# Smaller first loads in a new order, batch-norm powers in two pieces, and a new order of work at the start of an eight-core attention and expert kernel

## What was changed

The constants are packed in another order and loaded in three pieces instead of two; the first group's tokens come in two pieces instead of one; the first expert weights come ahead of the second group's turned tokens. The batch-norm power is taken for each layer by itself. The pair sums lose their second level on GpSimd, and VectorE sums twice the width. The products that centre W, W1, W3 and b3 are made in one place and copied together (b3 by itself). All four orders of stages are new, and two idle products (warm.2) stand ahead of the first expert product. The count of warm products goes from 9 to 11.

```diff
-for _name, _width in (("wt", P), ("w1", P), ("a", 1), ("bn", 5 * 2 * NE), ("w2", P), ("lng", P), ("lnb", P), ("b1", 1),
-                      ("b2", 1), ("wr", NE), ("br", NE), ("bo", P), ("w3t", P), ("b3", P)):
+for _name, _width in (("wt", P), ("a", 1), ("bn", 5 * 2 * NE), ("w1", P), ("w3t", P), ("b3", P), ("b1", 1), ("b2", 1),
+                      ("w2", P), ("lng", P), ("lnb", P), ("wr", NE), ("br", NE), ("bo", P)):
     PACK[_name] = slice(_at, _at + _width)
     _at += _width
 PACK_WIDTH = _at
 PACK_FIRST = PACK["a"].stop
+PACK_SECOND = PACK["w2"].stop
...
+            half = GB * P // 2
             sp.dma_start(packed[:, 0:PACK_FIRST], pack[:, 0:PACK_FIRST]).then_inc(s.w_landed, 16)
-            sp.dma_start(tok_in[0][:, 0:GB * P], tok[0][:, 0:GB * P]).then_inc(s.x0_landed, 16)
-            sp.dma_start(tok_in[0][:, GB * P:], tok[0][:, GB * P:]).then_inc(s.tok0_landed, 16)
-            sp.dma_start(packed[:, PACK_FIRST:], pack[:, PACK_FIRST:]).then_inc(s.pack_landed, 16)
-            sp.dma_start(xt[1][:, :], xt_in[0]).then_inc(s.xt1_landed, 16)
+            sp.dma_start(tok_in[0][:, 0:half], tok[0][:, 0:half]).then_inc(s.x0_landed, 16)
+            sp.dma_start(tok_in[0][:, half:2 * half], tok[0][:, half:2 * half]).then_inc(s.x0_rest_landed, 16)
+            sp.dma_start(tok_in[0][:, 2 * half:], tok[0][:, 2 * half:]).then_inc(s.tok0_landed, 16)
+            sp.dma_start(packed[:, PACK_FIRST:PACK_SECOND], pack[:, PACK_FIRST:PACK_SECOND]).then_inc(s.pack_landed, 16)
             sp.dma_start(tok_in[1][:, :], tok[1]).then_inc(s.tok1_landed, 16)
             sp.dma_start(flat(e1t), e1t_in).then_inc(s.e1_landed, 16)
+            sp.dma_start(xt[1][:, :], xt_in[0]).then_inc(s.xt1_landed, 16)
+            sp.dma_start(packed[:, PACK_SECOND:], pack[:, PACK_SECOND:]).then_inc(s.rows_landed, 16)
             sp.dma_start(flat(e2), e2_in).then_inc(s.e2_landed, 16)
...
                 if name == "wprep":
                     pe.wait_ge(s.wt_centred, 1)
                     pe.matmul(WA_PSUM, wt_c[:, :], a_col, start=True, stop=True).then_inc(s.wa_done, 1)
+                if name == "ends":
+
+                    pe.wait_ge(s.pack_landed, 16)
                     pe.wait_ge(s.centre_ready, 1)
                     pe.matmul(W_PSUM[:, 0:P], wt_c[:, :], centre[:, :], start=True, stop=True)
-                    pe.matmul(W_PSUM[:, P:2 * P], wt_c[:, :], w1, start=True, stop=True).then_inc(s.w_done, 1)
-                if name == "ends":
-
-                    pe.wait_ge(s.pack_landed, 16)
-                    pe.wait_ge(s.w_ready, 1)
-                    pe.matmul(W3_PSUM, w3t, centre[:, :], start=True, stop=True)
+                    pe.matmul(W_PSUM[:, P:2 * P], wt_c[:, :], w1, start=True, stop=True)
+                    pe.matmul(W_PSUM[:, 2 * P:3 * P], w3t, centre[:, :], start=True, stop=True)
                     pe.matmul(B3_PSUM, b3, centre[:, :], start=True, stop=True).then_inc(s.ends_done, 1)
                 if name == "x0_turn":
-                    pe.wait_ge(s.x0_landed, 16)
+                    pe.wait_ge(s.x0_landed if i == 0 else s.x0_rest_landed, 16)
                     pe.wait_ge(s.ident_ready, 1)
...
-                if name == "w_copy":
-                    act.wait_ge(s.w_done, 1)
-                    act.activation(w_ready_sb[:, :], W_PSUM, ACT.Copy).then_inc(s.w_ready, 1)
                 if name == "ends":
                     act.wait_ge(s.ends_done, 1)
-                    act.activation(w3_c[:, :], W3_PSUM, ACT.Copy).then_inc(s.w3_ready, 1)
+                    act.activation(w_ready_sb[:, :], W_PSUM, ACT.Copy).then_inc(s.w_ready, 1)
                     act.activation(b3_hi[:, :], B3_PSUM, ACT.Copy).then_inc(s.b3_hi_ready, 1)
...
                 if name == "sums1":
-                    dve.wait_ge(s.e1_fours, 1)
-                    dve.tensor_reduce(sums1[:, :], e1_pairs[:, :, 0:C // 2], AX, ALU.add).then_inc(s.e1_summed, 1)
+                    dve.wait_ge(s.e1_paired, 1)
+                    dve.tensor_reduce(sums1[:, :], e1_pairs[:, :, :], AX, ALU.add).then_inc(s.e1_summed, 1)
...
+                if name in ("bn1", "bn2"):
+                    l, t_ready = (0, s.t_ready) if name == "bn1" else (1, s.t2_ready)
+                    bn_rstd, s_ready, t_step = ((s.bn_rstd, s.s_ready, s.t_step), (s.bn_rstd2, s.s2_ready, s.t2_step))[l]
                     pool.wait_ge(s.bn_var, 1)
                     pool.wait_ge(s.consts_ready, 1)
-                    pool.tensor_tensor(rs_col[:, :, :], var_col[:, :, :], neg_half[:, :].rearrange("p (l e) -> p l e", l=2),
-                                       ALU.pow).then_inc(s.bn_rstd, 1)
-                if name == "bn2":
-                    pool.wait_ge(s.bn_rstd, 1)
-                    pool.tensor_tensor(s_col[:, :, :], g_col, rs_col[:, :, :], ALU.mult).then_inc(s.s_ready, 1)
-                    pool.wait_ge(s.s_ready, 1)
+                    pool.tensor_tensor(rs_col[:, l, :], var_col[:, l, :], neg_half[:, 0:NE], ALU.pow).then_inc(bn_rstd, 1)
+                    pool.wait_ge(bn_rstd, 1)
+                    pool.tensor_tensor(s_col[:, l, :], g_col[:, l, :], rs_col[:, l, :], ALU.mult).then_inc(s_ready, 1)
+                    pool.wait_ge(s_ready, 1)
                     pool.wait_ge(s.bn_step, 1)
-                    pool.tensor_tensor(t_col[:, :, :], t_col[:, :, :], s_col[:, :, :], ALU.mult).then_inc(s.t_step, 1)
-                    pool.wait_ge(s.t_step, 1)
-                    pool.tensor_tensor(t_col[:, :, :], t_col[:, :, :], be_col, ALU.add).then_inc(s.t_ready, 1)
+                    pool.tensor_tensor(t_col[:, l, :], t_col[:, l, :], s_col[:, l, :], ALU.mult).then_inc(t_step, 1)
+                    pool.wait_ge(t_step, 1)
+                    pool.tensor_tensor(t_col[:, l, :], t_col[:, l, :], be_col[:, l, :], ALU.add).then_inc(t_ready, 1)
...
                 if name == "e1_sum":
                     pool.wait_ge(s.e1_landed, 16)
                     pool.tensor_tensor(e1_pairs[:, :, :], e1t[:, :, 0:C], e1t[:, :, C:P], ALU.add).then_inc(s.e1_paired, 1)
-                    pool.wait_ge(s.e1_paired, 1)
-                    pool.tensor_tensor(e1_pairs[:, :, 0:C // 2], e1_pairs[:, :, 0:C // 2], e1_pairs[:, :, C // 2:C], ALU.add
-                                       ).then_inc(s.e1_fours, 1)
...
 PE_ORDER = order("""
-    warm.7 x0_turn.0 x0_turn.1 wprep fdot.0 fdot.1 warm.1 fdot.2 turn.0 ends turn.1 mix.0 mix.1 mlp1.0 mlp1.1 zmix.0
-    warm.1 mlp2.0 mlp2.1 zmlp.0 zmix.1 zmlp.1 fdot.3 fdot.4 turn.2 e1_turn.0 mix.2 e1_turn.1 mlp1.2 zmix.2 x_turn.0
-    x_turn.1 mlp2.2 L1.0 L1.1 zmlp.2 router.0 L1.2 L1.3 L2.0 rw_turn.0 L2.1 y_bias.0 route.0 L1.4 L1.5 x1_turn.0
...
+    warm.7 wprep x0_turn.0 x0_turn.1 fdot.0 fdot.1 ends warm.1 turn.0 turn.1 mix.0 mix.1 fdot.2 mlp1.0 mlp1.1 mlp2.0
+    mlp2.1 zmix.0 zmix.1 warm.1 zmlp.0 zmlp.1 fdot.3 turn.2 fdot.4 mix.2 e1_turn.0 e1_turn.1 mlp1.2 zmix.2 x_turn.0
+    x_turn.1 mlp2.2 warm.2 L1.0 L1.1 zmlp.2 router.0 L1.2 L2.0 rw_turn.0 L2.1 y_bias.0 route.0 x1_turn.0 L1.3 L1.4
...
 ACT_ORDER = order("""
-    xt0.0 xt0.1 wa_copy w_copy leaky.0 leaky.1 exp.0 leaky.2 exp.1 ends e1_abs.0 mix.0 mix.1 bn_abs e1_abs.1
-    leaky1.0 leaky1.1 leaky2.0 leaky2.1 exp.2 square.0 square.1 e1_fold.0 dots e1_fold.1 mix.2 e2_hi.0 e1_hi.0
-    e1_hi.1 leaky1.2 eo_hi.0 xt.0 xt.1 eo_hi.1 e2_hi.1 leaky2.2 h1.0 h1.1 feat.0 feat.1 square.2 ex.0 h1.2 exp.3
...
+    wa_copy xt0.0 xt0.1 leaky.0 leaky.1 exp.0 exp.1 ends e1_abs.0 e1_abs.1 mix.0 mix.1 bn_abs leaky1.0 leaky1.1
+    leaky.2 leaky2.0 leaky2.1 exp.2 square.0 square.1 e1_fold.0 dots e1_fold.1 mix.2 eo_hi.0 e1_hi.0 e1_hi.1 e2_hi.0
+    leaky1.2 xt.0 xt.1 exp.3 leaky2.2 feat.0 feat.1 h1.0 h1.1 e2_hi.1 eo_hi.1 ex.0 square.2 h1.2 rw_t.0 h2_relu.0
...
 DVE_ORDER = order("""
-    steady centre probs_zero w_centre stats_a.0 stats_a.1 mask weigh.0 weigh.1 probs.0 probs.1 pt.0 pt.1 stats_a.2
-    b3 sums1 weigh.2 stats_a.3 unit probs.2 gain.0 gain.1 x1.0 pt.2 stats_c.0 x1.1 stats_c.1 x1n.0 e1_lo.0 x1n.1
-    e1_lo.1 x_lo.0 x_lo.1 weigh.3 feat.0 feat.1 h1_lo.0 h1_lo.1 logit.0 gain.2 rw.0 spread.0 h1_lo.2 h1_lo.3 x1.2
...
+    steady probs_zero w_centre stats_a.0 stats_a.1 centre weigh.0 weigh.1 mask probs.0 probs.1 pt.0 pt.1 stats_a.2
+    sums1 b3 weigh.2 unit stats_a.3 probs.2 gain.0 gain.1 pt.2 x1.0 x1.1 stats_c.0 stats_c.1 weigh.3 x1n.0 x1n.1
+    e1_lo.0 e1_lo.1 x_lo.0 x_lo.1 feat.0 feat.1 stats_a.4 h1_lo.0 logit.0 h1_lo.1 rw.0 probs.3 spread.0 gain.2
...
 POOL_ORDER = order("""
-    consts rw_zero rstd_a.0 rstd_a.1 bn bn2 e1_sum rstd_a.2 size xb.0 e2_scale.0 scale1 rstd_b.0 rstd_b.1 e2_scale.1
-    rstd_c.0 rstd_c.1 rstd_a.3 e2_lo.0 e2_lo.1 eo_lo.0 eo_lo.1 rstd_b.2 xb.1 h2_lo.0 h2_lo.1 rstd_c.2 xb.2 xb.3
...
+    consts rw_zero rstd_a.0 rstd_a.1 bn bn1 e1_sum xb.0 rstd_a.2 size e2_scale.0 scale1 rstd_b.0 rstd_b.1 rstd_a.3
+    rstd_c.0 rstd_c.1 bn2 e2_scale.1 e2_lo.0 e2_lo.1 rstd_b.2 xb.1 rstd_a.4 eo_lo.0 eo_lo.1 h2_lo.0 rstd_c.2 h2_lo.1
...
```

(81 more changed lines are left out.)

41 lines of the change are left out of this document (11 added, 30 removed).

## The computation

```python
x = x + gnn(layernorm(x), adj)      # x: 8 x 2048 x 128, float32
x = x + ffn(layernorm(x))

def gnn(h, adj):                    # blocks of 64 positions, on the diagonal of adj
    Wh = h @ W
    e = leaky(Wh @ a, 0.2)
    scores = softmax(blocks(adj) * e[..., :, None], axis=-1)
    out = scores @ Wh
    y = leaky(out @ W1 + b1, 0.01)
    y = leaky(y @ W2 + b2, 0.01)
    y = y @ W3 + b3
    return layernorm(y + out) * ln_g + ln_b

def ffn(x):                         # 8 experts, all of them used
    w = softmax(mean(x, axis=0) @ Wr + br)
    h = relu(bn1(einsum('bfd,edh->bfeh', x, W1) + b1))
    h = relu(bn2(einsum('bfeh,ehk->bfek', h, W2) + b2))
    y = einsum('bfeh,ehd->bfed', h, Wo) + bo
    return einsum('bfed,fe->bfd', y, w)
```

## The kernel as it stood

| | before |
|---|---|
| time, median of 2 runs | 123.18 us (122.84 to 123.53) |
| profiled execution, its own time | 123.57 us |
| span of that execution's slowest core | 121.8 us |
| spans of its eight cores | 119.1 to 121.8 us |
| TensorE matmul, busy | 112.1 us (92%) |
| ScalarE, busy | 97.2 us (80%) |
| VectorE, busy | 92.1 us (76%) |
| GpSimd, busy | 87.0 us (71%) |
| first expert product L1 starts, core 6 | 29.80 us |

### One profiled run, no edit

The page is one execution under the profiler, slowest core; times in us unless marked ns, Lnnn a source line. Parts: engine busy times, 40 slices in busy tenths (PEclk is TensorE's granted clock), DMA queues, the critical chain, the costliest instruction groups (busy, mean ns, idle before and its releaser), DMA issues.

```text
span 121.8 us, 2041 instructions; the slowest of 8 cores (119.1 to 121.8 us)
## 1 busy us (share of the span) xinstructions
PE 112.1 (92%) x545; PEld 78.3 (64%) x546; DVE 92.1 (76%) x255; ACT 97.2 (80%) x248; POOL 87.0 (71%) x117
## 2 busy tenths in 40 slices
PE   5966899899999989999899999999999999999990
PEld 1756687766656646587654768677655667677760
DVE  6733764989999985997999976996959781687652
ACT  4232688989999959967969999768699999999920
POOL 5329879988991995199889446969509789399950
PEclk9997569999999999999999999999999999999999
DMA  3989981000000000000000002000020000002002
GB/s 87 156 246 339 309 308 46 0 3 0 0 0 0 0 0 5 0 0 0 3 0 3 0 0 92 0 0 0 0 86 0 0 5 0 3 0 86 3 0 86
DMA packets 2603, 5.68 MB, mean 47 GB/s; under 512 B 288, under 2 KB 800, under 8 KB 2592
## 3 DMA queue, kind: packets, MB, share of 16 engines
q1 hardware_dynamic: 2592, 5.56, 15.3%
HBM read 4.51 MB, written 1.05 MB: 46 GB/s over the span
## 4 chain that ended last, share of the span: by engine, by line
PE 42%; ACT 20%; POOL 11%; issue 9%; DVE 7%; DMA 6%; SPq 1%; DVEq 0%; POOLq 0%; ACTq 0%
POOL h_lo L1064 9%; DMA xt<-in_xt_dram 6%; PE Y L587 4%; PE Z L570 4%; PE Z L573 3%; PE Z L571 3%; PE Y L581 3%; PE Y L582 3%; PE Z L556 3%; ACT scores L635 3%; PE Z L557 2%; PE Z L560 2%; PE F L463 2%; ACT h_hi L729 2%; PE F L470 2%
## 5 line engine op out<-in xcount | busy, mean ns | idle before, releaser
L1064 POOL TENSOR_TENSOR h_lo<-h,h_hi 128x512 fp32r<-128x512 f32 x31 | 39.4, 1290 | 13.8 <-ACT h_hi L741 13.7
L924 DVE TENSOR_TENSOR h<-Z,route 128x512 f32<-128x512 f32 x32 | 21.7, 687 | 9.6 <-ACT Z L735 6.3
L735 ACT ACTIVATE Z<-Z,t_col,s_col 128x512 f32<-128x512 f32 x32 | 23.6, 753 | 1.1 <-PE Z L573 1.0
L915 DVE SCALAR_TENSOR_TENSOR h_lo<-Z,h_hi 128x512 fp32r<-128x512 f32 x32 | 21.2, 683 | 1.5 <-ACT h_hi L729 1.3
L741 ACT ACTIVATE h_hi<-h 128x512 fp32r<-128x512 f32 x32 | 19.9, 636 | 2.9 <-DVE h L924 1.9
L729 ACT ACTIVATE h_hi<-Z 128x512 fp32r<-128x512 f32 x32 | 18.7, 598 | 0.2
L570 PE MATMUL Z<-h_hi,e_hi 128*128 128x512 f32 x32 | 16.0, 501 | 0.0
L581 PE MATMUL Y<-h_hi,eo_hi 128*128 128x512 f32 x32 | 13.6, 425 | 0.0
L587 PE MATMUL Y<-h_lo,eo_hi 128*128 128x512 f32 x32 | 13.0, 406 | 0.1
L573 PE MATMUL Z<-h_lo,e_hi 128*128 128x512 f32 x32 | 12.6, 395 | 0.0
L582 PE MATMUL Y<-h_hi,eo_lo 128*128 128x512 f32 x32 | 12.6, 395 | 0.0
(11 more groups left out here) (182 smaller groups left out, 255.0 us busy)
## 6 DMA issues: line engine op xcount, KB each, us to landing
tok_in<-in_tok_dram SPq DMA_DIRECT2D x3, 384.0 KB, 11.9
xt<-in_xt_dram SPq DMA_DIRECT2D x3, 256.0 KB, 9.6
out_dram<-out_sb SPq DMA_DIRECT2D x3, 256.0 KB, 2.0
e1t<-in_e1t_dram SPq DMA_DIRECT2D x1, 512.0 KB, 9.0
e<-in_e_dram SPq DMA_DIRECT2D x1, 512.0 KB, 10.5
eo<-in_eo_dram SPq DMA_DIRECT2D x1, 512.0 KB, 12.5
packed<-in_pack_dram SPq DMA_DIRECT2D x1, 433.0 KB, 7.1
tok_in<-in_tok_dram SPq DMA_DIRECT2D x1, 256.0 KB, 3.0
```

Of the source, the lines that this page charges most:

```text
L735: act.activation(Z2[:, i % 2, :], Z2[:, i % 2, :], ACT.Relu, bias=t_col[:, 1, e:e + 1], scale=s_col[:, 1, e:e + 1]).then_inc(s.h2_relu_rea ...
L915: dve.scalar_tensor_tensor(h1_lo[d][:, :], Z1[:, i % 2, :], 0.0, h1_hi[d][:, :].bitcast(F32), ALU.max, ALU.subtract).then_inc(s.h1_lo_read ...
L924: dve.tensor_tensor(by_batch(h2[i % Q_DEPTH]), Z2[:, i % 2, :].rearrange("p (b q) -> p b q", q=C), route[g % 2][:, e, :].unsqueeze(1).broa ...
L1064: pool.tensor_tensor(h2_lo[i % DEPTH][:, :], h2[i % Q_DEPTH][:, :], h2_hi[i % DEPTH][:, :].bitcast(F32), ALU.subtract).then_inc(s.h2_lo_re ...
```

## Forecast, written ahead of the run

The prediction took the first 30 us, where TensorE waits on loads and other engines, as what counts: 2 us from the chains plus 1 us from the clock, 3 us off 123.2 us, gave 120.2 us, range 118.2 to 122.4 us.

## Measured

New time over old: 0.966, so faster.

The changed kernel takes 119.51 us (median of 11 runs, 119.04 to 120.01). The kernel before, timed beside it, took 124.23 us (median of 10 runs, 122.84 to 126.5). The ratio is 0.966, with a 95% interval of 0.962 to 0.970: 3.4% faster. In some executions, mostly of the kernel before, the cores of one die run at a lower clock and over 1% longer; the ratios and mean spans here leave them out, so 0.966 is not the quotient of the two medians.

A forecast was written before the change was run, and what follows sets the result against it.

The forecast's parts named there:

- Behind the start of the experts the matmuls run almost back to back, so only that start counts.: The change acts on the first 30 us, where TensorE waits; later its matmuls run almost back to back.
- The first mix 2 us sooner.: Early TensorE: waiting for constants instead of second group's turned tokens (1.92 us idle), the first mix starts 2 us sooner.
- The folding of the expert weights 2 us sooner.: GpSimd before the experts: one layer's power frees 1.5 us, dropped second-level pair sums 0.73 us; chain gains around 2 us.
- 1 us from the clock, added to the earlier start.: Slowest core: a shorter idle stretch spares 1 us of the 2.7 us between cores at clock 1.000 and 0.972.
- The way to no change,: Rival: TensorE idles as long before constants, clock still falls, full ScalarE absorbs the earlier start; 122.8 us; within 2% 0.37.

## Review

### Why the prediction was right about the time and wrong about where it came from

The forecast was 120.2 us in a range of 118.2 to 122.4 us, faster; 119.51 us was measured against 124.23 us before. The sum behind it was 2 us for an earlier start of the experts and 1 us for the clock, and nothing behind that start. Measured were 1.15 us for the start in the mean of the cores and 2.1 us behind it, and no term for the clock could be told apart. So the terms missed in opposite directions, and that their sum came out right is luck in part.

**Main cause.** The gain has two parts. From the first expert product to the last product the time fell from 87.9 us (88.5 on two cores) to 85.75 us, on every core, also on those at a full clock: this is the new order of stages. And the first expert product started 1.15 us earlier in the mean of the cores (29.05 to 27.90 us), through the new loads and the split power, in spite of that order, which asks more of the start. Before, a chain over GpSimd's low halves (2.5 us in pairs), its small powers (1.04 us), ScalarE's x1n (the normed x, 1.65 us) and VectorE reached TensorE only at 57 us; after, TensorE itself is the chain from 37 us to the last products. Two runs with one part each carry this. With the new start and the old orders behind the first expert product, the products started as early (27.70 us), but the rest took 89.3 us and the kernel 0.995 of the time before (0.990 to 1.001). With the new orders from 18 us on behind the old loads, power and pair sums, the rest fell to 86.9 us, but the experts started at 30.6 us, and the kernel took 0.998 (0.990 to 1.006). Both are joins of two orders, and lost some time at the join, so they do not show what a well-made half would be worth.

**Behind the start of the experts the matmuls run almost back to back, so only that start counts.** This is the step that failed: it put the time behind the start at nothing to gain, and 2.1 us came from there. TensorE was idle for only 1.5 us between the first expert product and the last, and is for 1.2 us now. But the same 416 products were busy for 86.8 us before and 85.0 us after, because a group of products that waits for its inputs piece by piece counts as busy: four transposes of x1n took 1.39 us behind a wait of 0.32 us, and 0.66 us without one after the change. That place and the products with the router's weights (0.95 us with their wait, 0.33 us after) make up 1.7 of the 2.1 us on the core with the full clock. Both waits stood on all eight cores in every run that kept the old orders there, and on none in the runs with the new orders.

**The first mix 2 us sooner.** Right in size: 13.31 to 11.62 us in the mean of the cores (13.92 to 11.05 us on the slowest). But it is not the chain that sets the experts. With only that wait taken away, the mix came as early as in the changed kernel (11.38 us) and the experts only 0.2 us earlier in the mean, 0.9 us on the latest core, and the kernel took 0.994 of the time before, which its interval (0.985 to 1.004) does not tell from 1. On a core whose tokens had landed early, the mix did not move at all (11.92 and 11.94 us).

**The folding of the expert weights 2 us sooner.** The single terms were right: one layer's power took 1.66 us in place of 3.04 us, and the second level of pair sums, 0.73 us, was gone. But GpSimd spent the room on another stage ahead of the sizes (1.28 us, and waits for constants), so that these came only 0.7 us earlier on one core and 0.1 us (15.60 to 15.50 us) on another. And the absolute sums, which were to hold this back no longer, stand wholly ahead of the mix's copy in the new order. The pieces were nevertheless needed: with the second layer's power put back ahead of the pair sums the experts started at 30.4 us and the kernel took 122.04 us, 0.993 of the time before. With the order of the loads put back, the expert weights held ScalarE for 1.4 to 4.0 us, the experts started at 30.8 us, 2.9 us later than in the changed kernel, and the kernel took 123.26 us, the time before. So the new order needs the early weights, to which the forecast gave no price of their own; but the 2.9 us are not what they saved the kernel before, in which half of those sums stood behind the copy.

**1 us from the clock, added to the earlier start.** Not shown as a term of its own, and the sum counts one stretch twice. The 2.7 us between the spans of two cores at 1.000 and at 0.972 were read as the clock's. But the clock was low only ahead of the experts (0.58 and 0.74 of full on the latter from 10 to 15 and 15 to 20 us, 1.00 from 20 us on), and behind their start a third core, at 0.971, took as long as the one at 1.000, 87.89 us each (88.5 us on two others, one of them at a full clock). What separates those two is when the experts start, 30.39 against 27.77 us, with late loads on the same cores. In the profiled executions the cores kept more of the clock (0.985 to 1.000 after, 0.971 to 1.000 before), and over many the slowest core gained about half a microsecond more than the mean one. How much of that is clock, how much loads, and how much a softmax product that GpSimd held up, as it did for over 1.5 us on two cores of another run with the old start, stays open: a core before at 1.000 and one at 0.986 both took 120.4 us. With the wait filled by eight idle products, four clocks stayed at 0.983 to 0.986, with the next gap from 13 to 15 us on the slowest core, and the kernel took 1.012 of the time before (1.000 to 1.025).

**The way to no change,** that a full ScalarE absorbs the earlier start, did not come true in the changed kernel. With the new start and the old orders the experts started 1.35 us earlier and 1.3 us were lost behind that, but as waits of TensorE for several engines; that ScalarE was the one is not shown.

The 1.1 us between 86.9 us (new orders behind the old start) and 85.8 us are idle time of TensorE, 2.2 us against 1.2 us. The fourth part's x took 2.16 us there instead of 1.13 us, beside a GpSimd product; that is most of it. Open is which of the moved stages takes away the waits between 34 and 57 us: three small steps moved alone (two powers on GpSimd and a set of statistics on VectorE) took the wait for x1n away on seven of eight cores, but made others (90.1 us or more behind the start of the experts, 1.022 of the time before).

### What to carry to other kernels

Read the stage where TensorE looks busy by the chain of work, not by its busy share: if the chain runs over other engines for 20 us, a new order can take 2 us out of it, and most of that can lie inside the time counted as busy. Compare how long the same group of products takes in two places. In a kernel with strictly ordered queues a start and the order behind it are one design: here each half alone, joined to the old other half, gave nothing clear of noise (0.5% and 0.2%), and both together 3.4%. A stage that is split is worth its price when a piece of it can stand where a large product would hold another engine. And differences between cores are worth placing before they are added up: here 2.6 of the 2.7 us between two cores lay ahead of the experts' start.

### What the runs showed of the hardware

GpSimd's large products hold VectorE's x1n (a tensor-scalar of 128x128 float32). Beside products of 128x512 the four pieces took 2.91 us, where they took 1.34 us otherwise; the last one took 1.30 us in place of 0.34 us and ended with the product. Beside the power over 8 columns, which lasted 1.64 us, they kept 0.34 us each. That is why the second layer's power, put exactly over these pieces, was worth 1.25 us at the start of the experts. A VectorE product of two tensors was held as well: the second softmax product took 1.69 us in place of 0.59 us beside GpSimd's pair sums of 128x512. Whether the size of GpSimd's instruction or its operation makes the difference is not told apart.

The Trainium skill, page "SBUF — State Buffer", section "Who interferes with whom", says that a VectorE instruction in a mode that takes both ports and a GpSimd instruction share a pair, that the one issued first has it for the whole instruction, and that "the other **fully blocks** (not throttle)"; tensor-scalar is named among those that can enter such a mode. If x1n ran in such a mode, which no row here shows, the trace agrees for the large products (1.30 us against 0.34 us), and not for the power: x1n ran beside its 1.64 us unhindered. Here the measurement decides.

GpSimd's power costs by the column: 2.92 to 3.06 us for 16 columns, 1.64 to 1.77 us for 8, mostly 1.04 us for 4 and 0.72 us for 2, so that splitting it cost some 0.3 us in all.

In the kernel before TensorE's granted clock was low only ahead of 20 us, on every core of the profiled execution, and once it was full again a core at 0.971 in the mean lost nothing more: 87.89 us from the first expert product to the last, as on a core at 1.000.
